# The merge of a sorted edge list over 128 rows, taken through its turns in two column sides

## The chip, the cores and the metric

One core of a Trainium2 chip runs the whole program. The metric is the device time of one execution in microseconds (us); the median of several executions counts. Five engines work side by side and meet in semaphores: TensorE (PE in the trace), VectorE (DVE), ScalarE (ACT), GpSimd (POOL) and SyncE (SP), which issues most transfers.

## The reference, cut to what matters

The model adds banded attention and then a mixture of four experts to 4096 tokens of 64 channels. The weights of the experts come from a graph attention over 262144 random edges plus one loop for each token:

```python
src = jnp.concatenate([edge_index[0], loops])
dst = jnp.concatenate([edge_index[1], loops])
e = leaky_relu(a_src[src] + a_dst[dst], 0.2)
ee = exp(e - segment_max(e, dst)[dst])
alpha = ee / (segment_sum(ee, dst)[dst] + 1e-16)
agg = segment_sum(h[src] * alpha[:, :, None], dst)      # then layer norm, top 2 of 4, softmax
out = sum over experts of gate * (gelu(x @ W1 + b1) @ W2 + b2)
```

The edge indices are drawn below 16384, and only 4096 tokens exist; indices past the end act as the last token or drop out. So the kernel first sorts the edges that count by destination, as keys that hold destination and source in one float32 number, and then gathers the source records in that order.

## The kernel before

The edges lie as 128 rows (partitions) of 2048 columns. While the attention of the tokens runs on TensorE and ScalarE, VectorE sorts inside each row with a bitonic network (`local_steps`), and at 64 columns of each block throws away the upper half, as most edges drop out. A count (`widest`) then says how many columns of a row still hold keys. If they are at most 256 (`NARROW`), the merge runs on 256 columns (`log_width` 8, so `mid` is 128), otherwise on 2048; `by_width` takes the branch. Every engine holds both branches in its code.

The merge (`merge`, lines 1373 to 1417) makes one sorted sequence out of 128 sorted rows. Its building block is `exchange(s)`: one step of the network at distance 2^s, which reads one of two key buffers and writes the other. It is two instructions on VectorE, the minima (line 1204) and the maxima (line 1205); with a block size k the direction alternates, and a step is four instructions, half as wide each. At the end of each step VectorE waits until its own results are written. `ordered(8)` is eight such steps, distances 128 to 1.

Steps at distances of rows can't be taken along a partition. So each of seven stages n = 1 to 7 (`STAGES`) goes like this:

1. VectorE raises `to_turn`; TensorE (`turn_keys`, line 1022) transposes columns 0 to 127 and 128 to 255, each into a PSUM bank of its own, and raises `turned` once, after both.
2. The outward copy: ScalarE takes the first half out of PSUM (`flip`, lines 444 and 445: a copy of one half of the elements, the negative of the other), VectorE the second (lines 446 and 447). VectorE waits for both.
3. `ordered(n, n)`: n steps of four instructions; in stage 7 seven steps of two.
4. `to_turn` again, TensorE transposes back; ScalarE takes the first half with a sign for each row (line 764), VectorE the second (line 1384). VectorE waits for both.
5. `ordered(8)`.

Ahead of stage 1 stand one pass of signs and an `ordered(8)`. After stage 7 the keys are split into sources and destinations (lines 1421 to 1424), SyncE writes them to memory and reads back the index lists (`load_idx`), and GpSimd gathers the records, 136 indirect transfers (line 601).

In between TensorE and ScalarE still owe 18 steps of the experts (`LATE_STEPS`), which are dealt out by hand: four ahead of the merge, one more before stage 1, and then after the turns by `OUT_SHARE` and `BACK_SHARE`: one after each turn back, five after the last, one after the outward turn of stages 6 and 7. A late step is the next step's first layer and its own second layer on TensorE (lines 842, 849, 853), a GELU on ScalarE (line 621), and after every second step the copy of the result out of PSUM (line 626). Each engine works strictly in its written order.

Of the kernel before, what the change touches and what calls it, by code (L numbers as in the profile page):

```python
# [40 lines left out]
COLS = EDGES // P  # L41
# [64 lines left out]
def build(nc, x, edges, w_in_t, w_out_t, w_gat, w1, w2, b2row, cols, rows, ident, band, iota, out):  # L106
    with ExitStack() as ctx:
# [68 lines left out]
        def two(name, shape, dt=F32):  # L176
# [105 lines left out]
        sort_step, to_turn, turned, evac_act = (  # L282
            sem(n) for n in ("sort_step", "to_turn", "turned", "evac_act"))
# [50 lines left out]
        STAGES = range(1, LOGE - LOGC + 1)  # L334
# [76 lines left out]
        def merge_plan(log_width):  # L411
            at, plan = SORTED_IN[log_width], {}
            at = (at + 1 + log_width) % 2
            for n in STAGES:
                plan[n, "out"] = at
                at = 1 - at
                plan[n, True] = at
                at = (at + n) % 2
                plan[n, "back"] = at
                at = 1 - at  # L420
                plan[n, False] = at
                at = (at + log_width) % 2
            plan["end"] = at
            return plan

        KEYS = [key_a, key_b]
# [3 lines left out]
        SHARE, OUT_SHARE, BACK_SHARE = (4, 1), (0, 0, 0, 0, 0, 1, 1), (1, 1, 1, 1, 1, 1, 5)  # L430
# [3 lines left out]
        def turned_half(log_width, h):  # L434

            return psSort[:, h * COLS // 2:h * COLS // 2 + (1 << (log_width - 1))]

        def flip(lib, dst, src, n):

            b = 1 << (n - 1)  # L440
            dst = dst.rearrange("p (a s b) -> p s a b", s=2, b=b)
            src = src.rearrange("p (a s b) -> p s a b", s=2, b=b)
            if lib is nc.scalar:
                lib.copy(dst[:, 0], src[:, 0])
                return lib.mul(dst[:, 1], src[:, 1], -1.0)
            lib.tensor_copy(dst[:, 0], src[:, 0])
            return lib.tensor_scalar(dst[:, 1], src[:, 1], -1.0, None, ALU.mult)
# [164 lines left out]
        def _(act):  # L612
# [137 lines left out]
            widest = act.value_load(cnt_i[0:1, 1:2], min_val=0, max_val=COLS)  # L750

            def evacuate(log_width):
                plan, mid, turns, at = merge_plan(log_width), 1 << (log_width - 1), 0, SHARE[0]
                at = SHARE[0] + SHARE[1]
                late_steps(SHARE[0], at)
                for n in STAGES:
                    turns += 1
                    act.wait_ge(turned, turns)
                    flip(nc.scalar, KEYS[plan[n, True]][:, 0:mid], turned_half(log_width, 0), n).then_inc(evac_act, 2)
                    late_steps(at, at + OUT_SHARE[n - 1])  # L760
                    at += OUT_SHARE[n - 1]
                    turns += 1
                    act.wait_ge(turned, turns)
                    nc.scalar.activation(KEYS[plan[n, False]][:, 0:mid], turned_half(log_width, 0), ACT.Copy,
                                         scale=col[:, COL_SIGN + n:COL_SIGN + n + 1]).then_inc(evac_act, 1)
                    late_steps(at, at + BACK_SHARE[n - 1])
                    at += BACK_SHARE[n - 1]
# [38 lines left out]
            turns = act.value_load(cnt_i[0:1, 6:7], min_val=1, max_val=TURNS)  # L806
# [18 lines left out]
        def _(pe):  # L825
# [172 lines left out]
            for a in range(3):  # L998
                tr = nc.tensor.transpose(psRows[:, a, :], ncnt[:, a:a + 1], idn[:, :])
# [10 lines left out]
            def turn_keys(log_width):  # L1010
                plan, turns, at = merge_plan(log_width), 0, SHARE[0] + SHARE[1]
                late_steps(SHARE[0], at)
                for n in STAGES:
                    for where, share in (("out", OUT_SHARE), ("back", BACK_SHARE)):
                        turns += 1
                        pe.wait_ge(to_turn, turns)
                        src = KEYS[plan[n, where]]
                        for h in range(2):
                            dst = turned_half(log_width, h)
                            for q in range((1 << (log_width - 1)) // P):  # L1020
                                c0 = (h << (log_width - 1)) + q * P
                                tr = nc.tensor.transpose(dst[:, q * P:(q + 1) * P], src[:, c0:c0 + P], idn[:, :])  # L1022
                        tr.then_inc(turned, 1)
                        late_steps(at, at + share[n - 1])
                        at += share[n - 1]
                assert at == len(LATE_STEPS)
# [85 lines left out]
            turns = pe.value_load(cnt_i[0:1, 6:7], min_val=1, max_val=TURNS)  # L1112
# [3 lines left out]
        def _(dve):  # L1116
            step = Chain(dve, dve_step)
            v = nc.vector
# [67 lines left out]

            done, now = [0], 0

            def exchange(s, k=None, width=COLS):


                nonlocal now
                a, b = KEYS[now][:, 0:width], KEYS[1 - now][:, 0:width]

                def view(t, d):
                    if k is None:
                        w = t.rearrange("p (a two c) -> p two a c", two=2, c=1 << s)
                    else:
                        w = t.rearrange("p (a d b two c) -> p two d a b c", d=2, b=1 << (k - s - 1), two=2, c=1 << s)[:, :, d]
                    return w[:, 0], w[:, 1]  # L1200
                for d in range(1 if k is None else 2):
                    (lo, hi), (olo, ohi) = view(a, d), view(b, d)
                    first, second = (ALU.min, ALU.max) if d == 0 else (ALU.max, ALU.min)
                    v.tensor_tensor(olo, lo, hi, first).then_inc(sort_step, 1)  # L1204
                    v.tensor_tensor(ohi, lo, hi, second).then_inc(sort_step, 1)  # L1205
                    done[0] += 2
                dve.wait_ge(sort_step, done[0])
                now = 1 - now
# [84 lines left out]
            at = Chain(dve, dve_attn)  # L1293
# [79 lines left out]
            def merge(log_width):  # L1373
                nonlocal now
                plan, width, mid = merge_plan(log_width), 1 << log_width, 1 << (log_width - 1)
                now, done[0] = SORTED_IN[log_width], sorted_by
                if log_width == LOGC:
                    sort_everything()
                last_node_edges(COLS if log_width == LOGC else COLS // 2)
                turns = evacs = 0  # L1380

                def signs(dst, src, n):

                    v.tensor_scalar(dst, src, col[:, COL_SIGN + n:COL_SIGN + n + 1], None, ALU.mult).then_inc(sort_step, 1)
                    done[0] += 1
                    dve.wait_ge(sort_step, done[0])

                def ordered(log_block, k=None):
                    for s in range(log_block - 1, -1, -1):
                        exchange(s, k, width)  # L1390

                signs(KEYS[1 - now][:, 0:width], KEYS[now][:, 0:width], 0)
                now = 1 - now
                ordered(log_width)
                for n in STAGES:

                    assert now == plan[n, "out"]
                    dve.sem_inc(to_turn, 1)
                    turns += 1
                    dve.wait_ge(turned, turns)  # L1400
                    now = 1 - now
                    flip(v, KEYS[now][:, mid:width], turned_half(log_width, 1), n).then_inc(sort_step, 1)
                    done[0] += 1
                    evacs += 2
                    dve.wait_ge(sort_step, done[0])
                    dve.wait_ge(evac_act, evacs)
                    ordered(n, n if n < STAGES[-1] else None)
                    assert now == plan[n, "back"]
                    dve.sem_inc(to_turn, 1)  # L1409
                    turns += 1  # L1410
                    dve.wait_ge(turned, turns)
                    now = 1 - now
                    signs(KEYS[now][:, mid:width], turned_half(log_width, 1), n)
                    evacs += 1
                    dve.wait_ge(evac_act, evacs)
                    ordered(log_width)
                assert now == plan["end"]


                cs = slice(0, width)  # L1420
                step(v.tensor_copy(pick[:, cs], KEYS[now][:, cs]))
                step(v.tensor_scalar(esrc[:, cs], pick[:, cs], LAST, None, ALU.bitwise_and))
                dve.sem_inc(src_ready, 1)
                step(v.tensor_scalar(edst[:, cs], pick[:, cs], LOGC + 1, None, ALU.arith_shift_right))
                dve.sem_inc(sorted_ready, 1)
# [361 lines left out]
```

## Time and profile before

| what | value |
|---|---|
| time, median of 3 runs | 541.75 us (541.71 to 543.69) |
| time of the profiled execution | 540.33 us |
| its span, first to last instruction | 538.4 us |
| busy VectorE | 427.5 us (79%) |
| busy TensorE, matmuls | 329.2 us (61%) |
| busy ScalarE | 212.7 us (40%) |
| busy GpSimd | 168.4 us (31%) |

The span is what the profile shows; the time of the same execution is 1.9 us longer, for what lies around the first and last instruction. In the rows of a timeline the first number is the start and the second the duration, both in us, and the bracket at the end is idle time of the engine ahead of the instruction and what ended it. One row may merge several instructions of a line ("x2").

### The profile page before, as it was taken

Reading aid. Unit: us, or ns where it says so; the run is one execution under the profiler, and the core shown is the slowest. Engines: PE = TensorE matmul, PEld = TensorE weight load, DVE = VectorE, ACT = ScalarE, POOL = GpSimd, SP = SyncE. Lnnn points to the kernel's source line nnn. Section 1 sums busy time; section 2 is a strip of 40 time slices with the busy share of each in tenths; the row PEclk is TensorE's granted clock in tenths of the full one; section 3 lists DMA queues with packets and bytes.
Section 4 is the critical chain, followed back from the end, with each engine's and each line's share of the span. In section 5 each row is a group of like instructions: output and inputs, shape, how many; then the busy total and the mean of one; then the engine's idle time right before and its main releaser. Section 6 shows DMA issues by size and latency. Waiting matters only on the chain.

```text
span 538.4 us, 7604 instructions
## 1 busy us (share of the span) xinstructions
PE 329.2 (61%) x2525; PEld 255.0 (47%) x2526; DVE 427.5 (79%) x1108; ACT 212.7 (40%) x433; POOL 168.4 (31%) x192
## 2 busy tenths in 40 slices
PE   0636979778696855875457858597657557254100
PEld 0323656546464544653334746487547547253100
DVE  4679889989999998767787588989976959576686
ACT  2326575575757643222112206045414315040252
POOL 3043101010110102000000377777777777760000
PEclk9999975655757655555555555587787586675755
DMA  8200000000000000310000200010011001100003
GB/s 211 106 1 0 1 1 0 0 0 1 1 0 1 0 0 1 24 13 1 1 0 1 36 10 9 9 10 9 9 9 10 9 8 9 10 10 0 3 0 80
DMA packets 21473, 8.13 MB, mean 15 GB/s; under 512 B 17493, under 2 KB 21045, under 8 KB 21173
## 3 DMA queue, kind: packets, MB, share of 16 engines
q1 hardware_dynamic: 17077, 6.20, 5.2%
q0 software_dynamic: 4352, 1.40, 3.1%
q8 instruction: 21, 0.34, 0.3%
q14 instruction: 23, 0.19, 0.1%
HBM read 5.82 MB, written 1.77 MB: 14 GB/s over the span
## 4 chain that ended last, share of the span: by engine, by line
DVE 30%; POOL 28%; PE 22%; issue 11%; ACT 4%; DMA 1%; SPq 1%; POOLq 0%; DVEq 0%; ACTq 0%
POOL room L601 25%; DVE room L1204 9%; DVE room L1205 7%; PE ps L853 4%; PE ps L842 4%; PE ps L954 2%; PE ps L1022 2%; DVE dense L1311 2%; PE ps L943 1%; PE ps L1058 1%; PE ps L972 1%; DVE y_all L397 1%; PE ps L919 1%; PE ps L906 1%; PE ps L849 1%
## 5 line engine op out<-in xcount | busy, mean ns | idle before, releaser
L601 POOL DMA_INDIRECT room<-node_records,idx x136 | 137.8, 1013 | 132.9 <-DMA idx<-sorted_src 91.7
L1204 DVE TENSOR_TENSOR room<-room 128x128 f32<-128x128 f32 (+3 forms) x223 | 87.9, 394 | 5.8
L1205 DVE TENSOR_TENSOR room<-room 128x128 f32<-128x128 f32 (+3 forms) x223 | 87.0, 390 | 0.0
L853 PEld LDWEIGHTS ps<-w_sb,hh 128*128 128x128 f32 x256 | 56.9, 317 | 7.3 <-issue 5.2
L853 PE MATMUL ps<-w_sb,hh 128*128 128x64 f32 x256 | 57.4, 403 | 0.0
L577 POOL TENSOR_SCALAR var<-var 128x4 f32<-128x4 f32 x8 | 3.4, 422 | 155.5 <-ACT sq L676 155.5
L1058 PE MATMUL ps<-room,dense 128*128 128x144 f32 x272 | 44.9, 330 | 6.0 <-DVE room L1559 6.0
L1058 PEld LDWEIGHTS ps<-room,dense 128*128 128x128 f32 x272 | 42.4, 228 | 6.0 <-issue 6.0
L1042 PE MATMUL ps<-idn_b,room 128*128 128x128 bf16 x136 | 16.2, 312 | 29.4 <-DVE room L1485 28.1
L943 PE MATMUL ps<-idn,dense 128*128 128x128 f32 x64 | 15.8, 401 | 30.0 <-ACT dense L702 30.0
L778 ACT CAST dense<-room 128x2176 f32<-128x2176 bf16 x8 | 33.9, 4234 | 0.0
L782 ACT ACTIVATE w_exp<-w_gap 128x48 f32<-128x48 f32 x8 | 1.9, 243 | 77.6 <-DVE w_gap L1577 77.6
L621 ACT ACTIVATE hh<-ps,col 128x512 f32<-128x512 f32 x32 | 22.0, 688 | 24.7 <-PE ps L842 24.6
L1042 PEld LDWEIGHTS ps<-idn_b,room 128*128 128x128 bf16 x136 | 14.3, 162 | 30.3 <-DVE room L1485 28.7
L943 PEld LDWEIGHTS ps<-idn,dense 128*128 128x128 f32 x64 | 10.7, 203 | 34.7 <-issue 34.6
L1289 DVE TENSOR_TENSOR ohs_lo_a<-room,iota_b 128x1024 bf16<-128x1024 bf16 x29 | 20.0, 688 | 8.9 <-PEq L1032 4.5
L1022 PE MATMUL ps<-idn,room 128*128 128x128 f32 x28 | 9.6, 447 | 25.3 <-DVEq L1409 15.2
L835 PE MATMUL ps<-ohs_hi_a,ohs_lo_a 128*128 128x32 bf16 x232 | 19.8, 241 | 6.9 <-DVE ohs_hi_a L1290 6.9
L835 PEld LDWEIGHTS ps<-ohs_hi_a,ohs_lo_a 128*128 128x128 bf16 x232 | 17.6, 163 | 10.5 <-DVE ohs_hi_a L1290 10.4
L1559 DVE TENSOR_TENSOR room<-ps,msg 128x1152 f32<-128x1152 f32 (+1 forms) x16 | 22.2, 1427 | 0.3
L774 ACT COPY dense<-ps 128x768 bf16<-128x768 bf16 (+1 forms) x24 | 16.8, 772 | 13.8 <-PE ps L1042 13.8
L842 PE MATMUL ps<-tT_late,w_sb 64*128 64x256 f32 x64 | 19.6, 711 | 2.7 <-ACT y_all L626 2.7
(304 smaller groups left out, 736.4 us busy)
## 6 DMA issues: line engine op xcount, KB each, us to landing
room<-node_records,idx POOLq DMA_INDIRECT x136, 2.4
room<-edges SPq DMA_DIRECT2D x2, 1024.0 KB, 8.1
x_sb<-x SPq DMA_DIRECT2D x1, 896.0 KB, 6.5
out<-t_sb SPq DMA_DIRECT2D x2, 352.0 KB, 3.2
node_records<-tab SPq DMA_DIRECT2D x1, 320.0 KB, 8.2
out<-t_sb SPq DMA_DIRECT2D x1, 320.0 KB, 2.9
w_sb<-w SPq DMA_DIRECT2D x1, 256.0 KB, 3.0
win<-w_in_t SPq DMA_DIRECT2D x1, 192.0 KB, 2.6
```

The costliest lines, as they stand in the source:

```text
L601: pool.indirect_dma_start(rec_all[:, g * CH + c, :], None, node_dram, bass.IndirectOffsetOnAxis(idx[:, g, c:c + 1], 0)).then_inc(rec_in[g] ...
L621: nc.scalar.activation(hh[:, e % 2, :, :], psF, ACT.Gelu, bias=col[:, COL_B1 + e:COL_B1 + e + 1]).then_inc(ff_sb, 1)
L778: nc.scalar.copy(oh_lo[g % 2], oh_b[:, :, 0:CH].rearrange("p n c -> p c n")).then_inc(oh_cast, 1)
L835: mm = nc.tensor.matmul(psC, ohs_lo[h][:, :, c], ohs_hi[h][:, :, c], start=False, stop=False, skip_group_check=True)
L842: nc.tensor.matmul(psF[:, c, :], w1_sb[rows_, e * FF:(e + 1) * FF], tokens_[rows_], start=True, stop=True).then_inc(ff_ps, 1)
L853: mm = nc.tensor.matmul(psZ[:, 2 * t + c, e % 2, :], hh[:, e % 2, c, t * P:(t + 1) * P], w2_sb[:, e * C:(e + 1) * C], start=False, stop=Tr ...
L943: tr = nc.tensor.transpose(psE[c][:, a, :], ev[:, a, :], idn[:, :])
L1042: tr = nc.tensor.transpose(psX[k][:, c - c0, :], oh_b[:, :, c], idn_b[:, :])
L1058: mm = nc.tensor.matmul(psD, oh_lo[g % 2][:, c, :], rhs2[:, c, :, :].rearrange("p a b -> p (a b)"), start=c == 0, stop=c == CH - 1, skip_g ...
L1204: v.tensor_tensor(olo, lo, hi, first).then_inc(sort_step, 1)
L1205: v.tensor_tensor(ohi, lo, hi, second).then_inc(sort_step, 1)
L1559: v.tensor_tensor(rhs2[:, cs], bcast(psHot[:, cs, :], 3, MSG), bcast(msg[:, cs, :], 2, WIN), ALU.mult).then_inc(rhs2_done, 1)
```

## The change

The two column halves (sides) of a stage go their own way from the step at distance 128 on. `exchange` gets a first column, and a new `ordered_half(h, ...)` orders one side's 128 columns alone. In a stage, VectorE makes the step at distance 128 over all 256 columns, then the seven steps of side 0 and raises `to_turn`, then the seven of side 1 and raises it again. TensorE waits ahead of each side's transpose and raises `turned` after each. ScalarE copies both sides out of PSUM with `flip`; VectorE no longer takes part in that copy. VectorE then waits for side 0's copy, makes the n steps of side 0, raises `to_turn`, waits for side 1's copy, makes its n steps and raises it. For the turn back ScalarE's half follows side 0's transpose; VectorE waits for both transposes and takes its half with the signs as before. The `ordered(8)` after the last stage stays whole. Late steps keep their places after the turns of both sides.

```diff
@@ ScalarE, evacuate
                 for n in STAGES:
-                    turns += 1
-                    act.wait_ge(turned, turns)
-                    flip(nc.scalar, KEYS[plan[n, True]][:, 0:mid], turned_half(log_width, 0), n).then_inc(evac_act, 2)
+                    for h in range(2):
+                        halves += 1
+                        act.wait_ge(turned, halves)
+                        flip(nc.scalar, KEYS[plan[n, True]][:, h * mid:(h + 1) * mid], turned_half(log_width, h),
+                             n).then_inc(evac_act, 2)
                     late_steps(at, at + OUT_SHARE[n - 1])
                     at += OUT_SHARE[n - 1]
-                    turns += 1
-                    act.wait_ge(turned, turns)
+                    act.wait_ge(turned, halves + 1)
+                    halves += 2
@@ TensorE, turn_keys
-                        turns += 1
-                        pe.wait_ge(to_turn, turns)
                         src = KEYS[plan[n, where]]
                         for h in range(2):
+                            turns += 1
+                            pe.wait_ge(to_turn, turns)
                             dst = turned_half(log_width, h)
...
-                        tr.then_inc(turned, 1)
+                            tr.then_inc(turned, 1)
@@ VectorE, merge
+                def ordered_half(h, log_block, k=None):
+                    for s in range(log_block - 1, -1, -1):
+                        exchange(s, k, mid, at0=h * mid)
...
-                ordered(log_width)
+                exchange(log_width - 1, None, width)
                 for n in STAGES:
+                    if n > STAGES[0]:
+                        exchange(log_width - 1, None, width)
+                    rows_in = now
+                    for h in range(2):
+                        now = rows_in
+                        ordered_half(h, log_width - 1)
+                        dve.sem_inc(to_turn, 1)
                     assert now == plan[n, "out"]
-                    dve.sem_inc(to_turn, 1)
-                    turns += 1
-                    dve.wait_ge(turned, turns)
-                    now = 1 - now
-                    flip(v, KEYS[now][:, mid:width], turned_half(log_width, 1), n).then_inc(sort_step, 1)
-                    done[0] += 1
-                    evacs += 2
-                    dve.wait_ge(sort_step, done[0])
-                    dve.wait_ge(evac_act, evacs)
-                    ordered(n, n if n < STAGES[-1] else None)
+                    turned_in = 1 - now
+                    for h in range(2):
+                        now = turned_in
+                        evacs += 2
+                        dve.wait_ge(evac_act, evacs)
+                        ordered_half(h, n, n if n < STAGES[-1] else None)
+                        dve.sem_inc(to_turn, 1)
                     assert now == plan[n, "back"]
-                    dve.sem_inc(to_turn, 1)
-                    turns += 1
-                    dve.wait_ge(turned, turns)
+                    halves += 4
+                    dve.wait_ge(turned, halves)
                     now = 1 - now
                     signs(KEYS[now][:, mid:width], turned_half(log_width, 1), n)
                     evacs += 1
                     dve.wait_ge(evac_act, evacs)
-                    ordered(log_width)
+                ordered(log_width)
```

## Rows read from the trace of the kernel before

**Rows 1.** The page: the chain that ended last by engine, and GpSimd's gathers.
```profile
DVE 30%; POOL 28%; PE 22%; issue 11%; ACT 4%; DMA 1%; SPq 1%; POOLq 0%; DVEq 0%; ACTq 0%
...
L601 POOL DMA_INDIRECT room<-node_records,idx x136 | 137.8, 1013 | 132.9 <-DMA idx<-sorted_src 91.7
```

**Rows 2.** Groups by line and shape, 200 to 300 us: count | busy us, mean ns.
```profile
L1204 DVE TENSOR_TENSOR room<-room 128x128 f32<-128x128 f32 x71 | 20.7, 292 | 3.1
...
L1204 DVE TENSOR_TENSOR room<-room 128x64 f32<-128x64 f32 x42 | 9.4, 224 | 1.1
```

**Rows 3.** Timeline: the merge's first instruction, the signs.
```profile
228.33 0.35 DVE L1384 TENSOR_SCALAR room<-room,col 128x256 f32<-128x256 f32 x1
```

**Rows 4.** Timeline, stage 2: last full step, outward turn, first of two four-instruction steps.
```profile
241.08 0.29 DVE L1204 TENSOR_TENSOR room<-room 128x128 f32<-128x128 f32 x1
241.29 0.28 DVE L1205 TENSOR_TENSOR room<-room 128x128 f32<-128x128 f32 x1
...
241.69 0.69 PE L1022 MATMUL ps<-idn,room 128*128 128x128 f32 x2 [1.76 <-DVEq L1398]
...
242.52 0.23 ACT L445 ACTIVATE room<-ps 128x64 f32<-128x64 f32 x1
242.56 0.21 DVE L447 TENSOR_SCALAR room<-ps 128x64 f32<-128x64 f32 x1
242.86 0.23 DVE L1204 TENSOR_TENSOR room<-room 128x64 f32<-128x64 f32 x1
243.01 0.22 DVE L1205 TENSOR_TENSOR room<-room 128x64 f32<-128x64 f32 x1
...
243.28 0.22 DVE L1205 TENSOR_TENSOR room<-room 128x64 f32<-128x64 f32 x1
243.53 0.23 DVE L1204 TENSOR_TENSOR room<-room 128x64 f32<-128x64 f32 x1
```

**Rows 5.** Timeline, stage 2: last instruction ahead of the turn back, and the turn.
```profile
243.94 0.22 DVE L1205 TENSOR_TENSOR room<-room 128x64 f32<-128x64 f32 x1
244.28 0.69 PE L1022 MATMUL ps<-idn,room 128*128 128x128 f32 x2 [1.90 <-DVEq L1409]
...
245.00 0.37 ACT L764 ACTIVATE room<-ps,col 128x128 f32<-128x128 f32 x1 [2.25 <-PE ps L1022]
245.00 0.35 DVE L1384 TENSOR_SCALAR room<-ps,col 128x128 f32<-128x128 f32 x1 [0.84 <-PE ps L1022]
245.48 0.29 DVE L1204 TENSOR_TENSOR room<-room 128x128 f32<-128x128 f32 x1
```

**Rows 6.** Line 1022 alone: ns of one transpose, shortest/median/longest.
```profile
L1022 PE MATMUL ps<-idn,room x28: 421/422/477, 234.1 to 294.0; 128*128 128x128 f32 x28
```

**Rows 7.** Timeline, stage 1: last full step, outward turn, its first step.
```profile
232.63 0.28 DVE L1205 TENSOR_TENSOR room<-room 128x128 f32<-128x128 f32 x1
...
234.14 0.64 PE L1022 MATMUL ps<-idn,room 128*128 128x128 f32 x2
...
235.26 0.27 DVE L1204 TENSOR_TENSOR room<-room 128x64 f32<-128x64 f32 x1
```

**Rows 8.** Timeline, VectorE far behind the merge: two independent instructions on 24 columns.
```profile
380.71 0.18 DVE L1576 TENSOR_TENSOR w_gap<-mrun,w_top 128x24 f32<-128x24 f32 x1
380.81 0.17 DVE L1577 TENSOR_TENSOR w_gap<-w_new,w_top 128x24 f32<-128x24 f32 x1
```

**Rows 9.** Timeline, VectorE behind the merge: lines 1421, 1422, 1424; `sem_inc` before the last.
```profile
299.18 0.29 DVE L1421 CAST room<-room 128x256 int32<-128x256 f32 x1
...
299.51 0.29 DVE L1422 TENSOR_SCALAR room<-room 128x256 int32<-128x256 int32 x1
...
299.95 0.29 DVE L1424 TENSOR_SCALAR room<-room 128x256 int32<-128x256 int32 x1
```

**Rows 10.** Timeline, stage 1: ScalarE's copy that ends the late step after the turn back.
```profile
236.18 0.69 PE L1022 MATMUL ps<-idn,room 128*128 128x128 f32 x2 [1.41 <-DVEq L1409]
...
239.96 0.58 ACT L626 COPY y_all<-ps 128x512 f32<-128x512 f32 x1 [1.18 <-PE ps L853]
```

More of the change, by code:

```diff
@@ L752, in evacuate @@
             def evacuate(log_width):
-                plan, mid, turns, at = merge_plan(log_width), 1 << (log_width - 1), 0, SHARE[0]
+                plan, mid, halves, at = merge_plan(log_width), 1 << (log_width - 1), 0, SHARE[0]
                 at = SHARE[0] + SHARE[1]
@@ L1187, in _, with exchange @@
             done, now = [0], 0
-            def exchange(s, k=None, width=COLS):
+            def exchange(s, k=None, width=COLS, at0=0):
                 nonlocal now
-                a, b = KEYS[now][:, 0:width], KEYS[1 - now][:, 0:width]
+                a, b = KEYS[now][:, at0:at0 + width], KEYS[1 - now][:, at0:at0 + width]
                 def view(t, d):
@@ L1379, in merge @@
                 last_node_edges(COLS if log_width == LOGC else COLS // 2)
-                turns = evacs = 0
+                halves = evacs = 0
                 def signs(dst, src, n):
```

## The prediction, made before the change was run

> **What bounds the kernel now.** I read the page first: the chain that ended last lies 30% on VectorE and 28% on GpSimd, and GpSimd's gathers (line 601) stood idle 91.7 us for the index list that the merge produces [rows 1]. So the merge delays everything behind it one for one, as long as it ends on VectorE. The groups by line say what the merge consists of: short instructions on 128 or 64 columns, 292 and 224 ns each [rows 2]. Half the columns save only a quarter of the duration; that is the point on which this change turns. Then I went through the timeline of the merge step by step. It runs from 228.33 us [rows 3] to 299.18 us [rows 9], 70.85 us.
>
> **Prices before.** A next instruction that needs no result starts 0.21 us after a 128-column one (241.08 to 241.29) and about 0.14 us after a 64-column one (242.86 to 243.01; three of them, to 243.28, take 0.42). The next step, which needs the results, starts when the last has ended: 243.28 plus 0.22, plus 0.03 [rows 4]. So:
> - a whole step F of two 128-column instructions is 0.21 + 0.28 + 0.04 = 0.53 us;
> - a four-instruction step K on 64 columns is 243.53 - 242.86 = 0.67 us [rows 4];
> - the outward turn of stage 2 begins where the next step would have, at 241.61, and ends at 242.86: 1.25 us [rows 4]. Stages 3 to 7 repeat it. In stage 1 it is longer: 232.95 to 235.26, 2.31 us, since TensorE begins at 234.14 only, behind a late step [rows 7]. Sum 6 x 1.25 + 2.31 = 9.8 us;
> - the turn back goes from 244.19 to 245.48, 1.29 us [rows 5]; seven make 9.0 us.
> Check: 64 F (33.9), 21 K (14.1), 7 F of stage 7 (3.7), signs 0.4, turns 18.8 give 70.9 us against 70.85 seen.
>
> **What the change adds.** The same comparisons are made in more and shorter instructions on the engine that sets the end, each side's steps one behind the other.
> - A side's step H has two 64-column instructions: 0.14 plus the last one's 0.25 (243.28 to 243.53 [rows 4]) = 0.39 us. Two sides cost 0.78 for 0.53, 0.25 more. There are 7 stages x 7 steps plus the 7 of stage 7: 56 x 0.25 = 14.0 us.
> - A side's alternating step Q has four instructions on 32 columns. No row shows that form at close quarters. Below lies 24 columns: pitch 0.10, duration 0.18 [rows 8]; above 64 columns: 0.14 and 0.22 [rows 4]. I take a quarter of the way up: 3 x 0.105 + 0.22 = 0.53 us. Two sides cost 1.06 for 0.67, 0.39 more; 21 such steps (1 + 2 + ... + 6) make 8.2 us. At the 24-column price Q is 0.51 (0.35 more, 7.4 us); if 32 columns cost as much as 64, Q is 0.67 and the 21 steps add 14.1 us.
> Together 22.2 us, bounds 20.3 (with H one hundredth cheaper) to 29.2.
>
> The Trainium skill speaks against such a change: its page "VectorE: DVE Perf Modes", section "Rules for kernel authors", says to minimize the count of operations, not of semaphores. The Trainium skill's "Vector Engine (DVE) Microarchitecture Reference", section "Measured stream behaviour on trn2", prices an instruction at 1.0417 ns a column and some 75 ns. That gives 0.208, 0.142 and an estimated 0.108 us for 128, 64 and 32 columns; the rows agree on the first two, and by it the sum would be about 0.4 us longer.
>
> **What it takes away.** The turn of side 0 outward is hidden behind the seven steps of side 1 (7 x 0.39 = 2.7 us). What has to fit: 0.12 us until TensorE starts (241.57 to 241.69 [rows 4]), one transpose, then ScalarE's two copies, which end 0.34 us after the 0.72 us of two transposes (242.75 against 242.41 [rows 4, 5]). The second of two transposes is worth 0.69 - 0.42 = 0.27 us [rows 4, 6], so a side's turn takes 0.12 + 0.45 + 0.34 + 0.1 = 1.0 us. Side 1's turn is hidden behind side 0's n steps: 0.53 us in stage 1, 1.06 in stage 2, more after. Only in stage 1 does it stick out, by what the 0.53 and the signals around it leave, 0.1 to 0.4 us. Without the cover each stage would pay 1.0 us more.
> What stays is signals. A `sem_inc` on VectorE delays what is behind it: line 1424 starts 0.15 us after line 1422 has ended, line 1422 0.04 after line 1421 [rows 9], so 0.11 us. Three per stage (the fourth belongs to the turn back) are 0.33, and two waits that find their count reached I put at 0.03 each, between nothing and 0.05. So of 9.8 us there remain 7 x 0.4 + 0.1 = 2.9, and 6.9 us are saved.
> The turn back is not hidden at its end: VectorE waits for both sides. It saves the second transpose, 0.27 us, and the wait for ScalarE, whose half now follows side 0's transpose: the next step began 0.11 us after ScalarE's end and 0.13 after VectorE's own (245.37, 245.35, 245.48 [rows 5]), and could begin 0.04 after the latter. I take 0.35 x 7 = 2.4 us; with the transpose alone 1.9 us.
>
> **Queues.** The late step after a turn back is on TensorE and ScalarE while VectorE orders the next sides. In stage 1 ScalarE ends it at 240.54, 4.4 us after TensorE started the turn [rows 10], 4.1 with one transpose less. VectorE needs 0.45 + 0.48 for the turn and its signs [rows 5, 6], then F and 7 H, 4.2 us in all, before side 0 wants TensorE, and another 0.6 before it wants ScalarE; and nobody needs the copy until side 1 is ordered, 2.7 us later. In stages 6 and 7 the late step behind side 1's outward transpose can hold up side 0's turn back, but VectorE waits for that only after side 1's 2.7 to 3.2 us. So ScalarE's 14 additional copies, which queue ahead of the late steps, cost nothing. The five last late steps start with the last turn, from which the merge's end keeps its distance, so the histogram and the gathers shift as a block.
>
> **Sum.** 22.2 - 6.9 - 2.4 = 12.9 us more. The profiled execution (540.33 us, a span of 538.4 and 1.9 around it) becomes 553.2; it lies 1.4 us below the median of the runs, 541.75, to which the same sum gives 554.6 us. That is the forecast: slower by 2.4%.
>
> **Rivals.**
> 1. *Small instructions at the full 64-column price.* If 32 columns take no less than 64, Q = K and the addition grows by 5.9: 560.5 us. For it: the fixed part dominates already at 64. Against: the 0.10 us pitch at 24 columns [rows 8].
> 2. *The turns are not hidden.* If a late step on TensorE or ScalarE, or the order of the waits, leaves one turn of 1.0 us exposed in every stage, 7 us come back: 561.6. Against: the margins above, of 2 us or more except in stage 1. It would show as VectorE's idle time ahead of the n steps.
> 3. *Cheaper sides, the other way:* faster than before. This decides at the price of a side's step. The turns save 9.3 us; the 77 doubled steps must not cost more than that, so 0.12 us each instead of 0.25 to 0.39. If a side's step cost just half of a whole one (0.27 and 0.34), they would cost nothing, and the kernel would take 541.75 - 9.3 = 532.4 us. That needs the wait for VectorE's own results to vanish, and rows of just this width, 0.14 and 0.25, are against it [rows 4].
> 4. *Partly cheaper sides:* the fixed part of a 32-column instruction is smaller than thought (Q = 0.45): 42 x 0.08 = 3.4 less, 551.2 us; with cheaper waits too, down to 548.
> That the change does not take effect is excluded: the shapes of 128 columns [rows 2] say that the 256-column branch runs.
>
> **Chances.** Forecast, 551 to 558.5 us: 0.70. Rivals 1 and 2 together, up to 562: 0.15. Rival 4, 547.5 to 551: 0.08. Rival 3: 0.04 faster, 0.03 for a cancellation within 0.5% of before, which is about what a measurement of this kernel can tell from no change. So slower 0.93. The range is 547.5 to 561.0: it takes in the low bounds and rival 1, and leaves out rival 3 and the end of rival 2.
>
> **What would show it.** VectorE's instructions in the merge grow by some 180. Groups on 128x64 with a pitch of 0.14 and on 128x32 with about 0.105 us; the 128x128 ones shrink to the 15 whole steps. Idle time ahead of the outward steps gone except in stage 1; ahead of line 1384 still 0.5 to 0.6 us per turn. Merge length 83 to 84 us, and the gathers start about 13 us later, at 317. I am wrong if 32-column instructions come at another pitch, if `sem_inc` costs more than 0.11 us between sides, or if VectorE shows waits for ScalarE in stages 2 to 7.

## The result, and the profile after

| | before | after |
|---|---|---|
| time, median | 541.73 us (537.66 to 543.69, 4 runs) | 555.0 us (554.88 to 556.44, 4 runs) |
| time of the profiled execution | 540.33 us | 556.44 us |
| its span | 538.4 us | 554.5 us |
| the merge in it (start of the signs to start of the split into sources) | 70.85 us | 84.33 us |

The changed kernel is slower, ratio 1.0253 (95% interval 1.022 to 1.0287). The forecast was 554.6 us, in a range of 547.5 to 561.0.

The page of the changed kernel, the chain that ended last and two of the costliest groups (the steps are now on lines 1206 and 1207), against [rows 1]:

```profile
DVE 38%; POOL 27%; PE 15%; issue 12%; ACT 3%; DMA 2%; SPq 1%; DVEq 1%; POOLq 0%; ACTq 0%
...
L601 POOL DMA_INDIRECT room<-node_records,idx x136 | 141.7, 1042 | 146.5 <-DMA idx<-sorted_src 105.4
L1206 DVE TENSOR_TENSOR room<-room 128x64 f32<-128x64 f32 (+4 forms) x321 | 103.2, 322 | 9.9 <-ACT room L445 0.4
```

VectorE's share of the chain went up from 30 to 38%, TensorE's down from 22 to 15. Only a part of this is the transposes: in the stretch of the merge they had 13% of the chain before and 5% after, about 10 and 4 us. Half of the drop lies ahead of them. Before, the chain followed the late steps from 213.7 us to stage 1's transposes, which ended at 234.78, 19 us of it on TensorE; in the changed kernel VectorE is the chain there, and TensorE has 1 us. GpSimd waited 105.4 us for the index list instead of 91.7.

The steps by shape, 227 to 320 us of the changed kernel (count | busy us, mean ns | idle before), against [rows 2]:

```profile
L1206 DVE TENSOR_TENSOR room<-room 128x64 f32<-128x64 f32 x112 | 25.2, 225 | 4.8
...
L1206 DVE TENSOR_TENSOR room<-room 128x32 f32<-128x32 f32 x84 | 15.9, 189 | 2.9 <-ACT room L445 0.4
...
L1206 DVE TENSOR_TENSOR room<-room 128x128 f32<-128x128 f32 x15 | 4.4, 292 | 0.5
```

The 128-column pairs went from 71 to the 15 whole steps that were foretold; 112 pairs on 64 columns (225 ns) and 84 on 32 (189 ns) do their work. VectorE's idle time that the profile puts down to ScalarE is 0.4 us in the whole merge, two gaps of stage 1.

Timeline of the changed kernel, stage 2 from the last step of side 0 to the second step of side 0 after the outward turn, against [rows 4]:

```profile
239.34 0.22 DVE L1207 TENSOR_TENSOR room<-room 128x64 f32<-128x64 f32 x1
...
239.68 0.48 PE L1024 MATMUL ps<-idn,room 128*128 128x128 f32 x1 [0.74 <-DVEq L1409]
239.71 0.23 DVE L1206 TENSOR_TENSOR room<-room 128x64 f32<-128x64 f32 x1
...
240.30 0.23 ACT L445 ACTIVATE room<-ps 128x64 f32<-128x64 f32 x1
...
242.22 0.22 DVE L1207 TENSOR_TENSOR room<-room 128x64 f32<-128x64 f32 x1
...
242.56 0.47 PE L1024 MATMUL ps<-idn,room 128*128 128x128 f32 x1 [2.40 <-DVEq L1409]
242.59 0.19 DVE L1206 TENSOR_TENSOR room<-room 128x32 f32<-128x32 f32 x1
242.70 0.19 DVE L1207 TENSOR_TENSOR room<-room 128x32 f32<-128x32 f32 x1
...
243.12 0.19 DVE L1206 TENSOR_TENSOR room<-room 128x32 f32<-128x32 f32 x1
```

Side 0 is raised at 239.56 and copied at 240.53, 1.0 us later, while side 1 is ordered until 242.44. VectorE goes on at 242.59, 0.15 us behind side 1, as it does behind any side (239.56 to 239.71). The turn is hidden as intended; what it is hidden behind costs more. A step of four 32-column instructions takes 243.12 - 242.59 = 0.53 us, where one on twice the columns took 0.67.

The signs and the end of the merge in the changed kernel, against [rows 3, 9], and GpSimd's first and last gather in it:

```profile
227.19 0.35 DVE L1386 TENSOR_SCALAR room<-room,col 128x256 f32<-128x256 f32 x1
...
311.52 0.29 DVE L1430 CAST room<-room 128x256 int32<-128x256 f32 x1
...
316.76 1.20 POOL L601 DMA_INDIRECT room<-node_records,idx  x1 [105.38 <-DMA idx<-sorted_src]
...
498.23 1.41 POOL L601 DMA_INDIRECT room<-node_records,idx  x1 [0.30 <-issue]
```

GpSimd's first and last gather in the kernel before:

```profile
304.24 1.20 POOL L601 DMA_INDIRECT room<-node_records,idx  x1 [91.72 <-DMA idx<-sorted_src]
...
482.02 1.17 POOL L601 DMA_INDIRECT room<-node_records,idx  x1 [0.30 <-issue]
```

These rows show why the two profiled executions lie 16.1 us apart and the medians 13.3: the merge is 13.5 us longer, begins 1.1 us earlier, and the gathers, which nobody changed, took 181.5 us from first to last instead of 177.8. In the profiled executions of the seven experiments below the gathers, unchanged there too, took 178.5 to 180.0 us, whatever the length of the merge. So the gathers differ by some 4 us between executions. The length of the merge in the trace is the sharper measure, and the experiments below are judged by it beside the time.

### The profile page after: what moved, and what is told of

Read it like the earlier page. It is cut to its first block, busy times and chain, and to the rows that moved or that the text cites. A ratio compares the mean times of both kernels' runs of the same rounds, so it can differ in the third digit from the quotient of the medians.

```text
span 554.5 us, 7807 instructions
## 1 busy us (share of the span) xinstructions
PE 331.4 (60%) x2525; PEld 254.6 (46%) x2526; DVE 445.1 (80%) x1290; ACT 215.4 (39%) x447; POOL 172.3 (31%) x192
## 4 chain that ended last, share of the span: by engine, by line
DVE 38%; POOL 27%; PE 15%; issue 12%; ACT 3%; DMA 2%; SPq 1%; DVEq 1%; POOLq 0%; ACTq 0%
POOL room L601 25%; DVE room L1206 12%; DVE room L1207 9%; PE ps L844 2%; PE ps L956 2%; PE ps L855 2%; DVE dense L1313 2%; PE ps L945 1%; PE ps L1060 1%; DVE y_all L397 1%; PE ps L974 1%; PE ps L908 1%; POOL rs L569 1%; DVE y_all L398 1%; POOL rs L578 1%
## 5 line engine op out<-in xcount | busy, mean ns | idle before, releaser
L601 POOL DMA_INDIRECT room<-node_records,idx x136 | 141.7, 1042 | 146.5 <-DMA idx<-sorted_src 105.4
L1206 DVE TENSOR_TENSOR room<-room 128x64 f32<-128x64 f32 (+4 forms) x321 | 103.2, 322 | 9.9 <-ACT room L445 0.4
L1207 DVE TENSOR_TENSOR room<-room 128x64 f32<-128x64 f32 (+4 forms) x321 | 101.5, 316 | 0.0
L855 PEld LDWEIGHTS ps<-w_sb,hh 128*128 128x128 f32 x256 | 58.2, 324 | 7.3 <-issue 5.2
L855 PE MATMUL ps<-w_sb,hh 128*128 128x64 f32 x256 | 58.7, 410 | 0.0
L1060 PE MATMUL ps<-room,dense 128*128 128x144 f32 x272 | 42.2, 316 | 5.9 <-DVE room L1568 5.9
L1060 PEld LDWEIGHTS ps<-room,dense 128*128 128x128 f32 x272 | 39.7, 216 | 6.0 <-issue 6.0
L1024 PE MATMUL ps<-idn,room 128*128 128x128 f32 x28 | 13.1, 469 | 35.8 <-DVEq L1409 18.8
L1044 PE MATMUL ps<-idn_b,room 128*128 128x128 bf16 x136 | 16.3, 313 | 29.2 <-DVE room L1494 28.0
L1024 PEld LDWEIGHTS ps<-idn,room 128*128 128x128 f32 x28 | 5.5, 198 | 42.5 <-DVEq L1409 21.9
L1568 DVE TENSOR_TENSOR room<-ps,msg 128x1152 f32<-128x1152 f32 (+1 forms) x16 | 22.2, 1427 | 0.3
```

The costliest lines, as they stand in the source:

```text
L601: pool.indirect_dma_start(rec_all[:, g * CH + c, :], None, node_dram, bass.IndirectOffsetOnAxis(idx[:, g, c:c + 1], 0)).then_inc(rec_in[g] ...
L855: mm = nc.tensor.matmul(psZ[:, 2 * t + c, e % 2, :], hh[:, e % 2, c, t * P:(t + 1) * P], w2_sb[:, e * C:(e + 1) * C], start=False, stop=Tr ...
L1044: tr = nc.tensor.transpose(psX[k][:, c - c0, :], oh_b[:, :, c], idn_b[:, :])
L1060: mm = nc.tensor.matmul(psD, oh_lo[g % 2][:, c, :], rhs2[:, c, :, :].rearrange("p a b -> p (a b)"), start=c == 0, stop=c == CH - 1, skip_g ...
L1568: v.tensor_tensor(rhs2[:, cs], bcast(psHot[:, cs, :], 3, MSG), bcast(msg[:, cs, :], 2, WIN), ALU.mult).then_inc(rhs2_done, 1)
```

## The experiments

| kernel | merge, us | time, median us | ratio to before (95%) |
|---|---|---|---|
| before | 70.85 | 541.7 | |
| after | 84.33 | 555.0 | 1.022 to 1.0287 |
| steps by side, turns as before | 92.96 | 563.71 | 1.0365 to 1.0437 |
| signals by side, whole steps | 70.10 | 541.19 | 0.996 to 0.9997 |
| after, signals by the steps themselves | 79.68 | 551.31 | 1.0123 to 1.0193 |
| whole steps, signals by the steps | 69.13 | 540.24 | 0.9945 to 0.9982 |
| smallest split | 69.60 | 538.63 | 0.9923 to 0.9967 |
| only the order by side | 80.86 | 551.79 | 1.016 to 1.0234 |
| whole steps, direct signals, late step moved | 68.02 | 539.31 | 0.9933 to 0.9972 |

**Steps by side, turns as before.** The kernel before, with the changed kernel's shorter instructions and nothing hidden:

```diff
-                ordered(log_width)
+                exchange(log_width - 1, None, width)
                 for n in STAGES:
+                    if n > STAGES[0]:
+                        exchange(log_width - 1, None, width)
+                    by_side(log_width - 1)                        # side 0's steps, then side 1's
...
-                    ordered(n, n if n < STAGES[-1] else None)
+                    by_side(n, n if n < STAGES[-1] else None)
...
-                    ordered(log_width)
+                ordered(log_width)
```

> The kernel before, with all steps by side as in the changed one, but the turns as before: one signal after both sides, ScalarE and VectorE each copy a half. Theory (the extra instructions cost the time, the hidden turns give a part back): the merge, from its signs to the line that splits the keys, takes 70.85 + 22.2 = 93 us, less about 1 us because stage 1 no longer waits for a late step: 92; time about 563 us, slower than the changed kernel by 8. Rival (the 13 us come from the signals, the waits and ScalarE's added copies): the split alone adds 5 us or less, time below 547.

Measured: merge 92.96 us, time 563.71. The shorter instructions alone cost 22.1 us, and 23.2 if one leaves out that stage 1 no longer waits for a late step. Against it the changed kernel's merge is 92.96 - 84.33 = 8.6 us shorter: that is what hiding the turns gave back. The rival, that signals and copies are to blame, is out. In this kernel's timeline the outward turn of stage 1 starts right after the last step:

```profile
233.71 0.69 PE L1022 MATMUL ps<-idn,room 128*128 128x128 f32 x2 [0.52 <-DVEq L1409]
...
234.44 0.23 DVE L446 COPY room<-ps 128x64 f32<-128x64 f32 x1 [0.84 <-PE ps L1022]
...
234.89 0.22 DVE L1204 TENSOR_TENSOR room<-room 128x32 f32<-128x32 f32 x1
```

From 233.71 to 234.89 are 1.18 us, as from TensorE's start to the first step in stage 2 before (1.17, [rows 4]): a turn costs the same, and only the steps grew.

**Signals by side, whole steps.** The other part of the change alone: TensorE and ScalarE as changed, VectorE's steps on 256 columns.

```diff
-                    for h in range(2):
-                        now = rows_in
-                        ordered_half(h, log_width - 1)
-                        dve.sem_inc(to_turn, 1)
+                    ordered(log_width - 1)
+                    dve.sem_inc(to_turn, 2)                       # likewise behind the n steps
```

> The changed kernel with whole steps of 256 columns in place of the steps by side; the turns are taken side by side and ScalarE copies all of the outward turn. Theory: nothing to hide and nothing added; the outward turn as long as before within 0.1 us, the turn back 0.08 us shorter: merge 70.3 us against 70.85, time 541 us, same as before. Rival (signals, waits and ScalarE's double copies cost the time): merge 77 us or more, time 548 or more.

Measured: merge 70.10 us, time 541.19. Moving all of the outward copy to ScalarE, with `turned` raised after each side, costs nothing. One signal instruction raises `to_turn` by two here, so what a second one costs VectorE is left to the next experiment. Timeline of that kernel, stage 2, outward:

```profile
242.45 0.69 PE L1024 MATMUL ps<-idn,room 128*128 128x128 f32 x2 [1.68 <-DVEq L1406]
242.96 0.22 ACT L444 COPY room<-ps 128x64 f32<-128x64 f32 x1 [1.57 <-PE ps L1024]
...
243.29 0.25 ACT L445 ACTIVATE room<-ps 128x64 f32<-128x64 f32 x1
243.57 0.23 DVE L1206 TENSOR_TENSOR room<-room 128x64 f32<-128x64 f32 x1 [1.23 <-ACT room L445]
```

ScalarE starts 0.51 us after TensorE instead of 0.72, and its four copies end in time: 1.12 us from the transposes to VectorE's first step, where two engines took 1.17.

**Signals by the steps themselves.** The last step of a side increments `to_turn` in place of `sort_step`; the separate signal and the wait for its own results go.

```diff
-                    v.tensor_tensor(olo, lo, hi, first).then_inc(sort_step, 1)      # both instructions
+                    v.tensor_tensor(olo, lo, hi, first).then_inc(to or sort_step, 1)
...
-                        dve.sem_inc(to_turn, 1)
```

> The changed kernel, but the last step of a side raises to_turn by its own instructions, with no separate signal instruction and no wait behind it. Theory (a separate signal costs VectorE 0.11 us): three per stage go, 7 x 0.33 = 2.3 us, and TensorE starts the last turn of a stage some 0.05 us earlier: merge 84.33 - 2.7 = 81.7 us, time about 552.5. Rival (the 0.11 us between sides is the wait for the engine's own results or the first instruction's start, not the signal): merge stays above 83.5.

Measured: merge 79.68 us, time 551.31: the merge is 4.65 us shorter, not 2.7. The signal is one half of it; the other I had left out. Timeline, VectorE and TensorE from side 0 to side 1 in stage 2:

```profile
240.87 0.22 DVE L1207 TENSOR_TENSOR room<-room 128x64 f32<-128x64 f32 x1
241.00 0.22 DVE L1206 TENSOR_TENSOR room<-room 128x64 f32<-128x64 f32 x1
...
241.14 0.48 PE L1024 MATMUL ps<-idn,room 128*128 128x128 f32 x1 [0.69 <-DVE room L1207]
```

Side 1's first instruction follows 0.13 us behind side 0's last, where in the changed kernel it was 0.37 (239.34 to 239.71): nothing in side 1 needs side 0's results, so the wait for them, 0.11 us, went with the signal's 0.11. Three changes of side at 0.22 are 0.66 us a stage. From one turn back to the next, stages 2 to 7 became 0.66 to 0.75 us shorter; stage 1 only 0.33, since VectorE now comes early enough there to wait 0.35 us for side 0's copy. TensorE starts 0.05 us after the instruction's end instead of 0.12.

**Whole steps, signals by the steps.** The kernel before with the same signals and `turned` raised after each side.

```diff
-                        tr.then_inc(turned, 1)
+                            tr.then_inc(turned, 1)                # after each side
...
-                    dve.sem_inc(to_turn, 1)                       # before either turn
```

> A version meant to beat both: the kernel before with whole steps, TensorE's turned signal after each side so that ScalarE's half starts early, and the last step of an order raising to_turn by its own instructions. Theory: outward turn 1.15 instead of 1.25 us, turn back 1.16 instead of 1.29: merge 69.2 us against 70.85, time 540.1, 0.3% faster than before. Rival (the turn is bound by TensorE's start and VectorE's own copy alone): merge 70.5 to 70.9, no difference.

Measured: merge 69.13 us, time 540.24, faster than before by 0.2 to 0.6%. Timeline, stage 2, the turn back, against [rows 5]:

```profile
242.69 0.22 DVE L1205 TENSOR_TENSOR room<-room 128x64 f32<-128x64 f32 x1
242.97 0.69 PE L1022 MATMUL ps<-idn,room 128*128 128x128 f32 x2 [1.78 <-DVE room L1205]
243.48 0.37 ACT L764 ACTIVATE room<-ps,col 128x128 f32<-128x128 f32 x1 [2.13 <-PE ps L1022]
243.69 0.35 DVE L1385 TENSOR_SCALAR room<-ps,col 128x128 f32<-128x128 f32 x1 [0.78 <-PE ps L1022]
244.08 0.29 DVE L1204 TENSOR_TENSOR room<-room 128x128 f32<-128x128 f32 x1
```

ScalarE starts at 243.48, 0.21 us ahead of VectorE; the next step begins 0.04 us after VectorE's own end, and the turn takes 244.08 - 242.94 = 1.14 us instead of 1.29.

**Smallest split.** Those signals, and only the last two steps of an order and the first of the n steps by side.

```diff
+                    steps(log_width - 1, SPLIT)                   # SPLIT = 2: whole steps down to distance 4
+                        for s in range(SPLIT - 1, -1, -1):
+                            exchange(s, None, mid, at0=h * mid, to=None if s else to_turn)
...
+                        exchange(n - 1, k, mid, at0=h * mid, to=None if n > 1 else to_turn)
+                    if n > 1:
+                        steps(n - 2, 0, k, to_turn)
```

> The smallest split that could pay: whole steps, but the last two steps of each order and the first of the n steps by side, signals raised by the steps themselves, ScalarE copies both sides outward. Theory (a hidden turn costs as many extra instructions as it gives back): per stage two H pairs and one Q pair more against a turn of 1.13 us that is hidden but for two stalls of some 0.2 us: the merge within 0.7 us of the 69.1 of the whole steps with direct signals; time 540 to 541. Rival (hiding pays if the cover is kept short): merge 67 us or less, time 538.

Measured: merge 69.60 us, 0.5 longer than with whole steps; time 538.63. The intervals of the times overlap (0.9923 to 0.9967 against 0.9945 to 0.9982), though the median leans the other way, 1.6 us below the whole steps; nothing in the merge shows why. By the merge, a split kept as short as the turn breaks even and no more: each of stages 2 to 7 is 0.1 us longer than with whole steps, and stage 1 is 0.2 shorter. Its stalls in the timeline, stage 2:

```profile
242.52 0.19 DVE L1208 TENSOR_TENSOR room<-room 128x32 f32<-128x32 f32 x1 [0.28 <-ACT room L445]
...
243.26 0.19 DVE L1208 TENSOR_TENSOR room<-room 128x32 f32<-128x32 f32 x1 [0.24 <-ACT room L445]
```

**Only the order by side.** The changed kernel with whole n steps:

```diff
-                    for h in range(2):
-                        now = turned_in
-                        evacs += 2
+                    now = 1 - now
+                    evacs += 4
...
-                        ordered_half(h, n, n if n < STAGES[-1] else None)
+                    ordered(n, n if n < STAGES[-1] else None)
```

> The changed kernel with the n steps whole: only the order of seven steps goes by side; VectorE waits for both copies. Theory: 49 steps cost 0.26 us more each (12.7); side 0's turn is hidden, side 1's stays with 1.0 us and a signal of 0.11, so 2.0 us of the outward turns come back and 0.6 of the turns back: merge 81 us, time about 552. Then the split of the n steps costs the changed kernel 3.4 us net. Rival (the n steps by side pay for themselves by hiding side 1's turn): merge 85 us or more, slower than the changed kernel.

Measured: merge 80.86 us, time 551.79. Splitting the order costs 10.0 us net, splitting the n steps on top of it another 3.5. So neither half of the split pays, added in this order; the n steps by side beside a whole order were not run. Here VectorE waits for side 1's copy in every stage, 7.0 us in all; in stage 2:

```profile
244.47 0.23 DVE L1206 TENSOR_TENSOR room<-room 128x64 f32<-128x64 f32 x1 [1.00 <-ACT room L445]
```

**Late step moved.** The whole steps with direct signals, `SHARE` (4, 0) instead of (4, 1) and six late steps behind the last turn instead of five.

> The whole steps with direct signals, and the late step ahead of stage 1 goes behind the last turn, so that stage 1's transposes need not wait for it. Theory: the merge loses the 1.06 us by which stage 1's outward turn was longer: 68.1 us against 69.13; the late steps end 3.3 us later relative to the merge, where VectorE's histogram waits for TensorE, but GpSimd's gathers set the end: time 539.2, another 0.2% faster. Rival (what the late steps delay behind the merge reaches the end): time 541 to 543.

Measured: merge 68.02 us, time 539.31, against 540.24 without. The two intervals overlap; the merge is 1.1 us shorter. VectorE now waits longer for TensorE behind the merge, 7.44 us against 3.96 (the first row is without the move, the second with it). The median fell by 0.9 us nevertheless, so at the end nothing of this is seen:

```profile
308.50 0.69 DVE L1290 TENSOR_TENSOR ohs_lo_a<-room,iota_b 128x1024 bf16<-128x1024 bf16 x1 [3.96 <-PEq L1032]
...
312.22 0.69 DVE L1290 TENSOR_TENSOR ohs_lo_a<-room,iota_b 128x1024 bf16<-128x1024 bf16 x1 [7.44 <-PEq L1032]
```

## Where the prediction held, and where it missed

The mechanism held, and the sum came close: 12.9 us forecast, 13.5 in the merge, 13.3 between the medians. It came so close in part by luck, as two misses went against each other: the additions were 1.0 us larger than forecast, the savings 0.4. By its steps:

- *Bound.* The merge's growth reached GpSimd's first gather (12.5 us later, with a merge that began 1.1 us earlier) and the end.
- *Side's step H.* 0.39 us forecast; the seven steps of side 0 in stage 2 start from 236.83 to 239.20, 0.395 apart. That half hundredth, and 0.528 for a whole step instead of 0.53 (the last seven of the merge, 307.82 to 311.52), make 0.7 us over 56 pairs: the largest part of the miss in the additions.
- *Alternating step Q.* 0.53 forecast from 24- and 64-column rows, 0.53 measured. Rival 1 (32 columns at the price of 64) and rival 4 (0.45) are out. From the price in the Trainium skill's "Vector Engine (DVE) Microarchitecture Reference", section "Measured stream behaviour on trn2", 0.108 us was estimated for 32 columns; the trace has 0.10 to 0.11 (242.59 to 242.70). Only stage 1's step is dearer in both kernels: its instructions start 0.12 to 0.14 us apart on 32 columns now (233.85 to 234.24), and 0.18 to 0.19 on 64 before. Its blocks alternate every two columns, so each instruction takes every fourth column; that this is the reason was not tested.
- *Additions together.* 22.2 forecast; 23.2 by the first experiment, stage 1's late step left out. The upper bound of 29.2 follows only with H one hundredth dearer; the terms as they stand give 14.0 + 14.1 = 28.1.
- *Hidden turns.* 9.3 us forecast with stage 1's 1.06; 8.6 + 1.1 = 9.7 measured. Rival 2 is out: VectorE has no wait for ScalarE in stages 2 to 7.
- *Signals.* 0.11 us each was right, and waits whose count is reached were free: the gap from a side's end to the next instruction is 0.15 us with such a wait (242.44 to 242.59) and without (239.56 to 239.71). I had put 0.03 on each, 0.4 us too much over seven stages. That the wait for VectorE's own results between sides is another 0.11 us, and needless, I did not see; it was in H, so the sum held, but the third experiment's expectation missed by it.
- *Stage 1.* I let only side 1's turn stick out there, by 0.1 us at least. That is what happened:

```profile
232.99 0.42 PE L1024 MATMUL ps<-idn,room 128*128 128x128 f32 x1
...
233.48 0.22 DVE L1207 TENSOR_TENSOR room<-room 128x64 f32<-128x64 f32 x1
...
233.56 0.23 ACT L445 ACTIVATE room<-ps 128x64 f32<-128x64 f32 x1
...
233.85 0.22 DVE L1206 TENSOR_TENSOR room<-room 128x32 f32<-128x32 f32 x1 [0.15 <-ACT room L445]
...
234.24 0.21 DVE L1207 TENSOR_TENSOR room<-room 128x32 f32<-128x32 f32 x1
...
234.71 0.22 DVE L1206 TENSOR_TENSOR room<-room 128x32 f32<-128x32 f32 x1 [0.26 <-ACT room L445]
```

  The gap ahead of side 0's step, 0.15 us (233.70 to 233.85), is the one behind any side; the gap ahead of side 1's, 0.26 (234.45 to 234.71), is 0.11 longer. For side 0 this was luck. TensorE was still at the late step ahead of stage 1 and took side 0 at 232.99, although its last step had ended at 230.83, and the copy ended at 233.79, just in time. The margins were worked out for the late steps behind the turns back, and not for this one; with the shorter changes of side of the third experiment it shows, as a wait of 0.35 us.
- *Turn back.* 0.94 us forecast, 0.98 measured (244.83 to 245.81 in stage 2), 0.3 us over seven.
- *Rival 3,* cheaper sides: nothing of it. Whether a split can pay at all was the open point behind it; the smallest split that was tried breaks even at best, by the merge.

The Trainium skill's "VectorE: DVE Perf Modes", section "Rules for kernel authors", says to minimize the count of operations, not of semaphores. The runs agree with the first half: the same comparisons in more instructions cost 22.1 us. The other half is not borne out for a separate signal and a wait for VectorE's own results: taking both, 0.22 us, out of the changes of side gained 4.65 us. What an increment costs that an instruction carries itself, no run shows, as the instructions of every step carry one.

## What to carry to other kernels

Before splitting work to hide a wait, price the split: two halves of a short instruction can cost far more than the whole. Here a step by side took 0.39 us twice where the whole step took 0.53 once. Hiding turns of about 1 us behind whole stages of such steps lost 13.5 us, and hiding them behind one or two split steps broke even at best in the merge. Ahead of that, shorten the wait itself: a signal raised by the last instruction, and one raised after each transpose rather than after both, together gave 1.7 us of a 71 us merge without any split.

## What the runs showed of the hardware

- A separate signal on VectorE delays the next instruction by 0.11 us (0.37 us from start to start at a change of side, 0.25 from step to step), the wait for its own last result by another 0.11 (0.25 against 0.14 without it). Without either the next 64-column instruction starts 0.13 us after the start of the last.
- TensorE starts 0.05 us after the end of an instruction that raises its semaphore, and 0.12 us where VectorE first waits and then signals.
- Independent instructions of two tensors on 32, 64 and 128 columns start 0.10, 0.14 and 0.21 us apart. In stage 1's alternating step, where they take every fourth column, it is 0.12 to 0.14 us on 32 and 0.18 to 0.19 on 64.
- The same 136 gathers took 177.8 to 181.5 us from first to last in nine profiled executions.
